# Score products of two 16-head attentions: full-height key blocks in four VectorE operations instead of quarter blocks in one

## The diff under test

The mask of heads becomes 128 rows by 8 heads instead of a repeated 64 rows by 4. `key_blocks` makes, for each half `c` of the 256 columns and each sequence `b`, one block of 128 rows by 8 heads by 64 keys, in four operations of 512 columns; before, it was one operation of 1024 columns. `scores` has four products of 128 rows, 64 outputs and 512 columns instead of eight of 64 rows, 64 outputs and 256 columns. The heads now come out in their natural order, so `column` goes. The blocks take the whole of `b1` of the slot (2048 columns) instead of its first half.

```diff
-    put("head", np.arange(P)[:, None] % 64 // HD == np.arange(64 // HD)[None, :])
+    put("head", np.arange(P)[:, None] // HD == np.arange(P // HD)[None, :])
...
-        def keys(p):
-            return b1[:, p, 0:1024].rearrange("p (q h s) -> p q h s", q=4, s=S)
-
-        def column(g):
-
-            return g % 4 // 2 * 4 + g // 4 * 2 + g % 2
+        def keys(p, c, b):
+            o = (c * 2 + b) * 512
+            return b1[:, p, o:o + 512]
...
                 def scores(t, a):
                     p, n = at(t)
-                    pe.wait_ge(s[f"kb{p}"], n * 2 + a + 1)
+                    pe.wait_ge(s[f"kb{p}"], (n * 2 + a) * 4 + 4)
                     pe.wait_ge(s[f"vv{p}"], (n * 2 + a) * 4 + 4)
                     for c in range(DC):
                         for b in range(2):
-                            for r in range(2):
-                                rows = slice(64 * r, 64 * r + 64)
-                                mm = pe.matmul(PS[64 * b:64 * b + S, 2 * p + r, c * 256:(c + 1) * 256], qT[rows, p, c, b * S:(b + 1) * S],
-                                               keys(p)[rows, 2 * c + b, :, :].rearrange("p h s -> p (h s)"), start=True, stop=True)
+                            mm = pe.matmul(PS[64 * b:64 * b + S, 2 * p + c, :], qT[:, p, c, b * S:(b + 1) * S], keys(p, c, b),
+                                           start=True, stop=True)
                     mm.then_inc(s[f"sc{p}"], 1)
...
-                                           probsT(p)[:, column(g), b * S:(b + 1) * S], start=True, stop=True, tile_position=(0, r))
+                                           probsT(p)[:, g, b * S:(b + 1) * S], start=True, stop=True, tile_position=(0, r))
...
                 def key_blocks(t, a):
                     p, n = at(t)
                     v.wait_ge(s[f"q{p}"], n * 2 + a + 1)
-                    x = PS[:, 2 * p, D:2 * D].rearrange("p (q s) -> p q s", s=S)
-                    v.tensor_tensor(keys(p), x.unsqueeze(2).broadcast_to([P, 4, 4, S]),
-                                    each(C("head"), S).unsqueeze(1).broadcast_to([P, 4, 4, S]), ALU.mult).then_inc(s[f"kb{p}"], 1)
+                    for c in range(DC):
+                        for b in range(2):
+                            o = D + c * P + b * S
+                            v.tensor_tensor(keys(p, c, b).rearrange("p (h s) -> p h s", s=S), over(PS[:, 2 * p, o:o + S], 8),
+                                            each(C("head"), S), ALU.mult).then_inc(s[f"kb{p}"], 1)
```

## The computation

```python
def _L0_attn_ref(x, Wq, Wk, Wv, Wo):        # 16 heads, Dh = 16
    q = (x @ Wq).reshape(B, T, H, Dh)
    k = (x @ Wk).reshape(B, T, H, Dh)
    v = (x @ Wv).reshape(B, T, H, Dh)
    scores = jnp.einsum('bthd,bshd->bhts', q, k)
    scores = scores * jnp.tril(jnp.ones((T, T)))
    attn = jax.nn.softmax(scores / T ** 0.5, axis=-1)
    return jnp.einsum('bhts,bshd->bthd', attn, v).reshape(B, T, H * Dh) @ Wo

def _L1_xattn_ref(q, latent_kv, Wq, Wkv_expand, Wout):   # NH = 16, HD = 16
    ...
    scores = jnp.einsum('bhqd,bhkd->bhqk', qh, kh) * inv_sqrt_d
    scores = jnp.where(causal, scores, jnp.finfo(scores.dtype).min)
    ...

x = x + _L0_xattn_ref(_layernorm(x), ctx_512, ...)
x = x + _L0_attn_ref(_layernorm(x), ...)
x = x + _L0_ffn_ref(_layernorm(x), ...)
x = x + _L1_xattn_ref(_layernorm(x), ctx_512, ...)
x = x + _L1_attn_ref(_layernorm(x), ...)
x = x + _L1_ffn_ref(_layernorm(x), ...)
```

## Where the time went without the edit

| | |
|---|---|
| time, median of 3 runs | 1689.87 us (1687.6 to 1692.01) |
| the profiled execution | 1687.6 us, span 1685.8 us |
| TensorE (PE) busy | 1557.3 us, 92% of the span |
| VectorE (DVE) busy | 1128.5 us, 67% |
| ScalarE (ACT) busy | 595.8 us, 35% |
| GpSimd (POOL) busy | 553.1 us, 33% |
| mean granted TensorE clock | 0.963 of full speed |

### One profiled run, no edit

The page is one execution under the profiler, slowest core; times in us unless marked ns, Lnnn a source line. Parts: engine busy times, 40 slices in busy tenths (PEclk is TensorE's granted clock), DMA queues, the critical chain, the costliest instruction groups (busy, mean ns, idle before and its releaser), DMA issues. The chain is left out here.

```text
span 1685.8 us, 34006 instructions
## 1 busy us (share of the span) xinstructions
PE 1557.3 (92%) x14224; PEld 1087.3 (64%) x14224; DVE 1128.5 (67%) x1745; ACT 595.8 (35%) x1038; POOL 553.1 (33%) x885
## 2 busy tenths in 40 slices
PE   7999679989996588999999999999999996999999
PEld 3444357867783356777777777777777774565556
DVE  4665487588564667888877888878888833644433
ACT  2223134335332344444544444444444431111110
POOL 1200052123111344664554664554654431000000
PEclk9999779999996889999999999999999997999999
DMA  7533300010000012211212211212211113200000
GB/s 214 158 92 93 69 1 1 14 38 2 1 1 0 23 27 48 55 45 34 55 33 55 54 43 35 48 41 55 48 49 37 41 28 116 116 1 0 13 1 13
DMA packets 150536, 75.76 MB, mean 45 GB/s; under 512 B 128304, under 2 KB 131632, under 8 KB 148592
## 3 DMA queue, kind: packets, MB, share of 16 engines
q1 hardware_dynamic: 150384, 73.60, 17.1%
HBM read 55.73 MB, written 17.83 MB: 44 GB/s over the span
## 5 line engine op out<-in xcount | busy, mean ns | idle before, releaser
L1719 DVE SCALAR_TENSOR_TENSOR acc<-PS,wc,acc 128x504 f32<-128x504 f32 (+2 forms) x384 | 281.4, 733 | 93.2 <-ACT acc L1452 84.1
L2004 PE MATMUL PS<-HT,wgu 128*128 128x512 f32 x384 | 173.9, 598 | 0.6 <-ACT HT L2050 0.6
L1452 ACT ACTIVATE acc<-PS,wc 128x512 f32<-128x512 f32 x128 | 87.7, 685 | 171.8 <-PE PS L1183 120.0
L1183 PE MATMUL PS<-HT,wv 128*128 128x512 f32 x256 | 128.6, 626 | 11.4 <-DVE acc L1719 11.4
L1183 PE MATMUL PS<-HT,wkq 128*128 128x512 f32 x256 | 124.4, 610 | 6.6 <-DVE acc L1719 4.7
L1729 DVE SCALAR_TENSOR_TENSOR y<-th,acc 128x512 f32<-128x512 f32 x128 | 114.6, 895 | 22.7 <-ACT th L1456 21.5
L1642 POOL TENSOR_TENSOR rr<-nm,con 128x16 f32<-128x16 f32 x16 | 46.8, 2925 | 239.3 <-DVE nm L1747 239.3
L1200 PE MATMUL PS<-wz,HT 128*128 128x256 f32 x512 | 123.5, 389 | 0.8 <-DMA wz<-in_gdn_w 0.8
L2004 PEld LDWEIGHTS PS<-HT,wgu 128*128 128x128 f32 x384 | 73.3, 192 | 74.9 <-issue 72.8
L1346 PE MATMUL PS<-wo,ogT 128*128 128x256 f32 x512 | 115.3, 383 | 3.5 <-DVE dl L1782 2.4
L2140 DVE SCALAR_TENSOR_TENSOR act<-th,PS 128x512 f32<-128x512 f32 x48 | 33.0, 687 | 127.4 <-ACT th L2064 127.4
(11 more groups left out here) (252 smaller groups left out, 3045.6 us busy)
## 6 DMA issues: line engine op xcount, KB each, us to landing
a_rows<-AT SPq DMA_DIRECT2D x16, 512.0 KB, 2.6
wk<-in_l0x_k SPq DMA_DIRECT2D x16, 384.0 KB, 3.6
wgu<-in_moe_gu SPq DMA_DIRECT2D x6, 1024.0 KB, 14.9
queries_scratch<-tts SPq DMA_DIRECT2D x32, 128.0 KB, 2.7
wkq<-in_gdn_w SPq DMA_DIRECT2D x16, 256.0 KB, 2.7
wv<-in_gdn_w SPq DMA_DIRECT2D x16, 256.0 KB, 2.8
wz<-in_gdn_w SPq DMA_DIRECT2D x16, 256.0 KB, 3.3
wo<-in_gdn_w SPq DMA_DIRECT2D x16, 256.0 KB, 2.9
```

The source lines that it names most:

```text
L1183: mm = pe.matmul(PS[:, QB[q], :], w[:, o:o + DK], HT[:, k, f * 512:(f + 1) * 512], start=(k == 0), stop=(k == DC - 1))
L1452: a.activation(acc[:, f, :], PS[:, QB[q], :], ACT.Copy, scale=wc[:, h % 2, 4 * c + 3:4 * c + 4]).then_inc(s["tap"], 1)
L1719: v.scalar_tensor_tensor(a0, p0, wc[:, h % 2, 4 * c + 2 - k:4 * c + 3 - k], a0, ALU.mult, ALU.add).then_inc(s["conv"], 1)
L2004: mm = pe.matmul(PS[:, 2 * (i % 2) + w, :], wgu[:, m, k, w, :], HT[:, k, f * N:(f + 1) * N], start=(k == 0), stop=(k == DC - 1))
```

## Forecast, written ahead of the run

The prediction took TensorE as the bound in most stretches of phase 2, VectorE around 360 to 400 us. Sum: 1689.9 + 13.6 (TensorE) + 8 (VectorE) = 1711.5 us; predicted 1711, 8 times in 10 between 1701 and 1725.

## Measured

The edit cost 0.58% of the run time.

| | before | after |
|---|---|---|
| time, median | 1690.48 us | 1703.03 us |
| ratio, 95% interval | | 1.0058 [1.0036, 1.0081] |
| span of the profiled execution | 1685.8 us | 1695.8 us |
| TensorE busy | 1557.3 us | 1570.0 us |
| VectorE busy | 1128.5 us | 1148.8 us |

The kernel became slower by 0.58%, 9.8 us of 1690 by the ratio, with an interval of 6 to 14 us. The forecast was a loss of 21.6 us.

The account below looks back on a forecast made before the run.

Parts of the forecast that it names:

- the scores steps of TensorE take longer: Phase 2, scores products on TensorE: each of sixteen steps grows by 0.85 us, from 1.09 to 1.94 us.
- the VectorE term: Phase 2, key blocks on VectorE: 24.6 us more work over sixteen passes, a third of it, 8 us, added to the time.
- TensorE's 13.6 us "nearly all on the path": Phase 2: sixteen longer scores steps add 13.6 us, nearly all to the time, since TensorE bounds where most of them stand.
- The strongest way to the other side: Phase 2: TensorE's 42 idle us absorb both additions, time stays at 1690 us; chance 0.04 for within 0.3%.

## Looking back

### Why the direction was right and the size was double

The forecast was 1711 us, a loss of 21.6 us. The measured loss was 9.8 us (6 to 14) by the ratio, about 1700.3 us and so just below the range given, 1701 to 1725; the median of four executions, 1703.0, lies within it. By either the loss was about half of the forecast.

**The main cause is as forecast: the scores steps of TensorE take longer, because the new products no longer use the two halves of the array's rows at the same time.** A step went from 1.09 to 1.94 us at full clock. With the new products alone, and VectorE's work as small as before (half of the key blocks was left unwritten), the kernel took 8.4 us more than the kernel before (ratio 1.0050 [1.0033, 1.0068]), of the 9.8 in all. The mechanism was isolated with the old kernel and one change, both products of a pair taken from rows 0 to 63, which leaves out the heads of rows 64 to 127: the same sixteen instructions of 64 rows, 64 outputs and 256 columns then took 1.99 us instead of 1.09, and the kernel became slower by 10.6 us. The Trainium skill, page "TensorEngine Tiling (Array Packing)", section "Key Properties", says that tiles of the array work independently, so that different ones can load and multiply in parallel; the 1.99 against 1.09 us agree.

**The step that failed most was the VectorE term.** The prediction took a third of the longer key blocks, 8 us, as exposed. With the new key blocks alone, and the products as before, the kernel took 1688.91 us against 1688.12 (ratio 0.9999 [0.9987, 1.0011]): nothing that can be measured, at most 1.9 us. Beside the new products it is as small: phase 2 grew by 7.4 us without the new key blocks and by 7.9 us with them, in one trace each. The work itself was close to the forecast: 20.2 us more busy time in the profile, not 24.6, as the four operations, with no wait between them, start about 0.6 us apart though each shows as 0.68. The Trainium skill, page "VectorE: DVE Perf Modes", section "The DRAIN you can't avoid", says that the next operation starts before the one in front is flushed out when it is not held, that is, not made to wait for all earlier ones. The trace agrees: four operations took 2.43 us, less than four times 0.68. What was wrong was to take a share of it as lost because VectorE is 86% busy in one stretch (34.5 us of 40 at 360 to 400 us). TensorE runs its steps in a fixed order, and between the queries' copy and the scores of the same tile it has other steps. In the timeline of the kernel after:

```profile
403.27 3.62 PE L589 MATMUL PS<-W,b 128*128 128x256 f32 x16
404.64 0.37 ACT L758 ACTIVATE qT<-PS 128x256 f32<-128x256 f32 x1
...
404.92 1.17 DVE L881 TENSOR_REDUCE rs<-b 128x8 f32<-128x1024 f32 x1
...
406.24 2.43 DVE L917 TENSOR_TENSOR b<-PS,con 128x512 f32<-128x512 f32 x4
...
406.73 1.04 PE L573 MATMUL PS<-con,b 128*128 128x128 f32 x8
...
408.73 1.94 PE L629 MATMUL PS<-b,qT 128*64 128x512 f32 x8 [0.97 <-DVE b L917]
```

The queries are there at 405.0 us, but a sum of the softmax (L881) stands ahead of the key blocks on VectorE. Even so their 2.43 us cost 0.97, since the end of L589 and L573 ran beside them. This is the only one of the sixteen scores steps whose products waited for key blocks; at two more the weight loads waited, 0.4 us together.

**The second step that failed was to put TensorE's 13.6 us "nearly all on the path".** The term was well sized (14.2 us in the profile), but phase 2 grew by 7.9. When the two traces are set side by side, step by step in TensorE's fixed order, the delay of the same step grows behind each scores step by 0.6 to 0.85 us at full clock and shrinks again behind most of them. One such place, before:

```profile
323.06 1.09 PE L634 MATMUL PS<-b,qT 64*64 64x256 f32 x16
...
324.08 0.66 PE L599 MATMUL PS<-con,hn 128*128 128x128 f32 x4
...
324.52 0.69 DVE L948 TENSOR_TENSOR b<-b,PS 128x512 f32<-128x512 f32 x1
...
325.26 1.94 PE L683 MATMUL PS<-qT,ug 128*128 128x128 f32 x15 [0.52 <-DVE b L948]
```

and after:

```profile
324.39 1.94 PE L629 MATMUL PS<-b,qT 128*64 128x512 f32 x8
...
325.85 0.69 DVE L945 TENSOR_TENSOR b<-b,PS 128x512 f32<-128x512 f32 x1
...
326.26 0.66 PE L596 MATMUL PS<-con,hn 128*128 128x128 f32 x4
...
326.75 2.51 PE L678 MATMUL PS<-qT,ug 128*128 128x128 f32 x21
```

Before, the next large step (L683) stood idle for VectorE's gated product; after, the longer scores step fills that gap. The scores start 1.33 us later than before, the step behind the gap 1.49: of 0.85 us only 0.16 are passed on. The forecast read the stretch as TensorE-bound from 38 busy us of 40, which it is on average; it did not look at what stood directly behind each scores step. Such gaps are small and soon full: with each product of the new kernel issued twice, 29.2 us more of TensorE, the time grew by another 28.7 us (known to about 6 us) and phase 2 by 30.5.

A further 1.4 us of the delay went away between 379 and 385 us, where the granted clock came back. The same sixteen instructions of another product (L564, after: L561), before and then after:

```profile
379.37 2.08 PE L564 MATMUL PS<-kvT,b 64*128 64x128 f32 x16 [0.37 <-DVE b L880]
```

```profile
383.36 1.16 PE L561 MATMUL PS<-kvT,b 64*128 64x128 f32 x16 [0.61 <-DVE b L875]
```

The stretches around them, before (busy PE, granted clock):

```profile
374.00:378.00 4.00, 2.39 (x13) 0.72 0.00 0
378.00:382.00 4.00, 3.63 (x24) 0.50 0.01 2
382.00:386.00 4.00, 4.00 (x63) 0.92 0.01 4
```

After:

```profile
374.00:378.00 4.00, 1.79 (x18) 1.00 0.37 107
378.00:382.00 4.00, 2.84 (x13) 0.62 0.02 4
382.00:386.00 4.00, 3.39 (x60) 0.96 0.00 0
```

Before, 4 us of nearly full work (3.63 us busy) ran at half clock; after, the low stretch began later and held less work (2.84 us busy at 0.62). The low clock also took something just ahead of this: the scores step at 366 us ran at it in both kernels and grew from 1.99 to 3.51 us, by 1.52 instead of 0.85. So the clock took 0.7 us there and gave back 1.4 us behind it. The gain did not come with every longer scores step: with both products of a pair from one row half the steps grew by about as much, but the clock stayed low in parts until 390 us, and phase 2 grew by 11.4 us. Of 14.2 us of added products and the 1.0 us that one step waited for key blocks, 7.9 are left; by subtraction, an estimate, gaps took up a little under 6 us and the clock the 1.4. Why the clock came back sooner in one kernel than in another is not shown.

**The strongest way to the other side**, that idle time takes up both additions (TensorE has 42 idle us in the phase) and nothing is lost, came true for VectorE's addition and for nearly half of TensorE's, but not for the rest. What stays open is the split between 7.9 us in phase 2 and 9.8 us by the ratio: the interval (6 to 14) holds both, and the identical code behind phase 2 took 2 to 5 us more in the other five traces than in that of the kernel before, also with the new key blocks alone, which cost nothing measurable.

### What to carry to other kernels

Products that use half the rows of the array and half its columns are not waste to be merged away: here those on different halves of the rows ran side by side (1.09 us a step against 1.99 on one half), and a block-diagonal operand made taller holds more zeros (here 7 numbers of 8 instead of 3 of 4). Before an addition is counted as lost or as free, go to the places where it stands in the engine's order and read what the next step waits for: a gap right behind it takes it up once, as far as the gap goes, and an operation on another engine costs only what other steps of the waiting engine do not cover. The average busy share of a stretch tells neither.

### What the runs showed of the hardware

- Sixteen instructions of 64 rows, 64 outputs and 256 columns in float32 took 1.09 us when the four products behind each other lay on different quarters of the array, and 1.99 us when they all took the same half of the rows: a factor of 1.8 for two halves.
- Four VectorE products of 512 columns in float32 with no wait between them, none reading what another wrote, show as 0.68 us each but took 2.43 us together; one of 1024 columns took 1.21 us.
- The granted clock of TensorE fell below full speed between 366 and 382 us of the kernel before, behind stretches with gaps: 0.63 at 366 to 370 us after 1.77 busy us of 4, and 0.72 and then 0.50 from 374 us on after 2.14 busy us of 4. When it came back differed between kernels: 0.92 and 0.96 of full speed in 382 to 386 us in the kernel before and the kernel after, still 0.51 in 386 to 390 us with both products from one row half, whose phase 2 took 3.5 us more than that of the kernel after.
